# Swapping the stationary and the streamed operand in a node tensor product's contraction

**Profiler page.** One profiled execution on the slowest core, in us unless ns is written; L12 is line 12 of the kernel. 1 busy time (PEld: TensorE's weight loads), 2 busy tenths in 40 slices (PEclk: granted clock), 3 DMA queues, 4 the chain that ended last, 5 costly groups with the idle time before them and its releaser, 6 DMA issues. The chain is left out here.

```text
span 11656.1 us, 203812 instructions
## 1 busy us (share of the span) xinstructions
PE 9937.6 (85%) x46345; PEld 7619.5 (65%) x46345; DVE 8690.8 (75%) x27690; ACT 4317.7 (37%) x15356; POOL 7989.2 (69%) x7158
## 2 busy tenths in 40 slices
PE   8578787777777887787888999999988999999977
PEld 4377777776776777777777777777764444444435
DVE  0866666666666666666678888888866999999976
ACT  3000000000000000000056666666643777777752
POOL 0288888888888888888856666666634777777743
PEclk9966666666666666666667666666666999999999
DMA  6455655555555555555511111111115887888894
GB/s 181 123 113 112 113 112 113 113 112 112 112 111 111 111 113 112 112 112 112 112 33 24 23 24 23 24 23 24 23 50 150 216 216 216 217 216 217 216 144 133
DMA packets 944904, 1321.81 MB, mean 113 GB/s; under 512 B 275637, under 2 KB 762879, under 8 KB 944741
## 3 DMA queue, kind: packets, MB, share of 16 engines
q0 software_dynamic: 535008, 964.86, 41.7%
q1 hardware_dynamic: 389827, 341.33, 9.2%
q10 hardware_dynamic: 20034, 15.22, 0.5%
HBM read 849.67 MB, written 471.16 MB: 113 GB/s over the span
## 5 line engine op out<-in xcount | busy, mean ns | idle before, releaser
L1064 PE MATMUL weight<-shared 128*128 128x64 f32 (+2 forms) x16640 | 3578.1, 389 | 1094.3 <-issue 814.5
L1064 PEld LDWEIGHTS weight<-shared 128*128 128x128 f32 x16640 | 3290.9, 286 | 1331.6 <-issue 1200.7
L503 POOL DMA_INDIRECT acc<-shared,sidx x1664 | 2689.5, 1616 | 520.4 <-issue 483.9
L551 POOL DMA_INDIRECT rectab<-shared x1666 | 1705.8, 1024 | 1037.8 <-issue 1000.3
L1304 ACT ACTIVATE shared<-weight 128x160 f32<-128x160 f32 x1664 | 504.3, 303 | 5025.5 <-PE weight L1064 5025.5
L578 POOL DMA_INDIRECT arena<-ftab,zz x1856 | 1761.9, 949 | 677.0 <-issue 533.2
L493 POOL DMA_INDIRECT arena<-prodtab,gidx x1664 | 1648.0, 990 | 681.2 <-issue 423.1
L1451 ACT ACTIVATE arena<-arena,zz 128x96 f32<-128x96 f32 x5568 | 1653.6, 363 | 540.4 <-DMA arena<-ftab,zz 524.8
L797 DVE SCALAR_TENSOR_TENSOR shared<-arena,shc 128x160 f32<-128x160 f32 x1664 | 642.1, 386 | 1604.1 <-DMA arena<-prodtab,gidx 1604.0
L1064 PE MATMUL bank<-WU,zzT 128*125 128x64 f32 x8000 | 1478.7, 351 | 238.2 <-ACT zzT L1304 237.6
L1064 PEld LDWEIGHTS bank<-WU,zzT 128*125 128x125 f32 x8000 | 1422.5, 269 | 334.0 <-ACT zzT L1304 333.5
(11 more groups left out here) (189 smaller groups left out, 13784.3 us busy)
## 6 DMA issues: line engine op xcount, KB each, us to landing
acctab<-zs SPq DMA_DIRECT2D x928, 224.5 KB
arena<-ftab,zz POOLq DMA_INDIRECT x1856
rectab<-shared POOLq DMA_INDIRECT x1666
arena<-prodtab,gidx POOLq DMA_INDIRECT x1664, 3.5
acc<-shared,sidx POOLq DMA_INDIRECT x1664
prodtab<-nout POOLq DMA_DIRECT2D x50, 531.2 KB, 7.7
rectab<-zeros SPq DMA_DIRECT2D x116, 176.0 KB
zz<-rectab SPq DMA_DIRECT2D x464, 44.0 KB
```

The costliest lines, as they stand in the source:

```text
L503: pool.indirect_dma_start(acc[j % n], bass.IndirectOffsetOnAxis(ap=sidx[:, j:j + 1].bitcast(u32), axis=0), sums[:, j, 0:width], None, comp ...
L551: pool.indirect_dma_start(rectab, bass.IndirectOffsetOnAxis(ap=rows_i[:, b, t:t + 1].bitcast(u32), axis=0), recs[:, b, t, :], None).then_i ...
L1064: return nc.tensor.matmul(o, a, c, start=start, stop=stop)
```

**Timings so far.**

- median of 3 runs: 11642.14 us (11620.14 to 11709.08)
- profiled execution: 11657.7 us, span 11656.1 us
- PE busy over the span: 9937.6 us, 85%
- DVE / ACT / POOL busy: 75% / 37% / 69%
- mean granted TensorE clock: 0.738

**Reference program.**

```python
out0 = (einsum('eu,ev,uvw->ew', x0, a0, wu000)                  # 64 x 64 -> 64
        + einsum('euk,evk,uvw->ew', x1, a1, wu110) / sqrt(3)    # 32 x 32 -> 64
       ) / sqrt(fan0)
ud0, ud1 = x0 @ lu0 / sqrt(64), einsum('euk,uv->evk', x1, lu1) / sqrt(32)
x = layernorm(x + x + merge(out0 + ud0, out1 + ud1))
```

**Modification.** In each contraction the weights (128 x 64) become the stationary operand and the transposed outer products (128 x 125) are streamed, so that bank 6 holds the scalar result with features on the partitions (64 x 125). The same holds for the product with `LU0`. ScalarE copies that to `scalarT`, and TensorE transposes it back in `node_major`, together with the product with `LU1`. This is done in the next tile, behind its second group of transposes; the copy to `linear` follows there too.

```diff
+        scalarT = sb("scalarT", [S0, NP])
...
                 for c in range(4):
                     weights = WU0[:, 4 * g + c, :] if g < 8 else WU110[:, 4 * (g - 8) + c, :]
-                    last = mm(bank[6][0:NP, 0:S0], zzT[:, g % 4, NP * c:NP * (c + 1)], weights,
+                    last = mm(bank[6][0:S0, 256:256 + NP], weights, zzT[:, g % 4, NP * c:NP * (c + 1)],
                               start=g == 0 and c == 0, stop=False)
...
                     if g == 7:
                         following()
+                    if g == 1 and not (isinstance(n, int) and n == 0):
+                        node_major(n - 1, 1 - b)
                     if g > 0:
                         contract_group(n, g - 1)
-                mm(bank[6][0:NP, 0:S0], x0T, LU0[:, :], start=False)
-                mm(bank[6][0:NP, S0:D], x1T, LU1[:, :]).then_inc(c_R, 1)
+                mm(bank[6][0:S0, 256:256 + NP], LU0[:, :], x0T, start=False).then_inc(c_S, 1)
+
+            def node_major(n, b):
+                pe.wait_ge(c_Ss, n + 1)
+                plain(nc.tensor)
+                nc.tensor.transpose(bank[6][0:NP, 0:S0], scalarT[:, :], ident[0:S0, 0:S0])
+                mm(bank[6][0:NP, S0:D], xT[0:96, b, NP:2 * NP], LU1[:, :]).then_inc(c_R, 1)
 
             pipelined(pe, NT, transpose_c, tensor_product)
+            node_major(NT - 1, 1)
...
                     copy(zzT[:, g % 4, :], bank[4 + g % 2][:, 0:4 * NP]).then_inc(c_zTs, 1)
+                    if g == 0 and not (isinstance(n, int) and n == 0):
+                        linear_out(n - 1)
...
+                act.wait_ge(c_S, n + 1)
+                wait(act, c_R, n)
+                copy(scalarT[:, :], bank[6][0:S0, 256:256 + NP]).then_inc(c_Ss, 1)
+
+            def linear_out(n):
                 act.wait_ge(c_R, n + 1)
-                wait(act, c_v, 4 * (n - 1) + 1)
+                if not (isinstance(n, int) and n == 0):
+                    act.wait_ge(c_v, 4 * (n - 1) + 1)
                 copy(linear[:, :], bank[6][0:NP, 0:D]).then_inc(c_Rs, 1)
```

More of the change, by code:

```diff
@@ L235, in program @@
                                                                  sems("c_st", 2))
-        c_ga, c_gd, c_M, c_zz, c_zzs, c_Rs = sem("c_ga"), sem("c_gd"), sem("c_M"), sem("c_zz"), sem("c_zzs"), sem("c_Rs")
+        c_S, c_Ss, c_ga, c_gd, c_M, c_zz, c_zzs, c_Rs = sem("c_S"), sem("c_Ss"), sem("c_ga"), sem("c_gd"), sem("c_M"), sem("c_zz"), sem("c_zzs"), sem("c_Rs")
         c_at, c_scat, c_recA, c_recD = sems("c_at", 2), sems("c_scat", 2), sem("c_recA"), sem("c_recD")
@@ L1187, in tensor_product @@
                 pe.wait_ge(c_Ts, n + 1)
-                x0T, x1T = xT[0:S0, b, 0:NP], xT[0:96, b, NP:2 * NP]
+                x0T = xT[0:S0, b, 0:NP]
                 for half in range(2):
@@ L1415, in _ @@
             nodes(NT // 2 - 1, True)
+            linear_out(NT - 1)
             root(NT - 1)
```

**After the run.** Faster: a run takes 3.1% less time than it did.

The changed kernel takes 11345.34 us (median of 4 runs, 11327.63 to 11352.88) against 11675.61 us for the kernel before (4 runs); the ratio is 0.9693, with a 95% interval of 0.9648 to 0.9739. It is 330 us faster; the prediction had 400.

A forecast was written before the change was run, and what follows sets the result against it. TensorE at a clock of 0.67 was taken to bound the node stage, then VectorE; 4 us saved on each of 100 nodes, 400 us, gave 11,240 us, range 11,110 to 11,720.

The forecast's parts named there:

- TensorE bounds the node stage at a clock of 0.67: Node stage: TensorE busy nine tenths of the time at mean clock 0.67, about 27.8 us a node.
- A pass of 103 ns becomes one of 137 ns at full clock, 2.7 us more a tile: Node-stage contraction: 80 passes, each 34 ns dearer at equal clock, 2.7 us a node at full clock.
- The new round trip costs 0.5 us: Node stage: extra transpose and round trip through ScalarE before the first contraction group add perhaps 0.5 us.
- The longer streams hold the clock near 1.0: Node stage: longer streams hold TensorE's clock near 1.0, so a contraction costs about 11 us instead of 15.
- The rival: Node stage: clock stays 0.67, passes of 249 ns add 5.0 us a node, about 12,050 us; slower by over 1%: 0.20.
- VectorE becomes the limit, and a tile takes 23.8 us: Node stage: VectorE limits at 22.1 us a node; with round trip and lags about 23.8 us.

The follow-up runs named there:

- only the hand-over deferred: Against the kernel before: operand order unchanged, only the LU1 product and the copy to linear deferred to the next tile; 11540.83 us, ratio 0.9868.

**Why the prediction was right, and where it was off.**

**The main cause is TensorE's clock.** In the node stage the granted clock rose from 0.66 to 0.97; with it a tile fell from 27.67 to 24.24 us, and the kernel by 330 us. The swap makes the contraction dearer in clock cycles and cheaper in time. Busy time of TensorE per tile, times the mean granted clock, is its work in microseconds at full clock (each kernel's window of 6000 to 8000 us):

| kernel | clock | PE busy a tile | at full clock | tile | time |
|---|---|---|---|---|---|
| before | 0.66 | 25.3 us | 16.7 us | 27.67 us | 11686 us |
| only the hand-over deferred | 0.73 | 23.0 us | 16.8 us | 25.94 us | 11541 us |
| weights streamed twice, not swapped | 0.94 | 19.1 us | 18.0 us | 24.53 us | 11355 us |
| only the operands swapped | 0.98 | 19.8 us | 19.4 us | 24.30 us | 11368 us |
| the change | 0.97 | 19.8 us | 19.2 us | 24.24 us | 11345 us |
| the change, 12 of 17 scatters | 1.00 | 19.3 us | 19.3 us | 23.36 us | 11286 us |

The change adds 2.5 us of work a tile and takes 5.5 us of busy time off it. A run that kept the old operand order and streamed the same weights twice shows that this is the clock and not the shorter load: it keeps the loads of 125 columns, only adds streamed columns, and gains 331 us. Nor does the lower clock go with more idle time: TensorE's waits came to 168 us of the 2000 in the kernel before, none over 1.0 us, and to 366 us in the changed one. The Trainium skill ("TensorE: Matmul & The Clock Gate", section "What's actually happening") says that the throttled clock is the default and that activity releases it. These runs agree in direction: the clock rose from 0.66 to 0.94 when columns were added to each pass, while TensorE's busy share of the window fell from 92% to 78%.

Point by point:

- *TensorE bounds the node stage at a clock of 0.67.* Right: a tile fell from 27.67 to 24.24 us when its busy time fell.
- *A pass of 103 ns becomes one of 137 ns at full clock, 2.7 us more a tile.* Too high: 126 ns, against 103 with no wait ahead of a group and 115 behind one, so 0.8 to 1.8 us for the contraction; the work of the whole tile, with the new transpose in it, grew by 2.5 us. The price was read from other passes, of the edge stage, that stream 128 columns behind a load of 128. The swapped form is even so the dearer one: with the old order and 128 streamed columns a pass took 110 ns.
- *The new round trip costs 0.5 us.* About right: TensorE waited 47.1 us for the copy to `linear` in 82 tiles, 0.57 us each, and the transpose is 0.32 us more.
- *The longer streams hold the clock near 1.0.* Right: 0.97. It still falls at times: behind a stop of TensorE of 2.22 us, the passes ran at half clock. With five of GpSimd's 17 scatters left out, TensorE's longest wait for `zzT` was 0.7 us, and the clock was 1.00.
- *The rival: the clock stays at 0.67 and the kernel takes 12,050 us.* It did not happen: 0.97 and 11345 us.
- *VectorE becomes the limit, and a tile takes 23.8 us.* This is the step that failed. The 23.8 us were 22.1 us for VectorE and 1.7 us for the round trip and lags. The 22.1 us came from 30 us in which TensorE ran 182 passes, enough for 1.36 tiles, while VectorE's busy time, 28.64 us, was enough for only 1.26: VectorE is busy 22.7 to 22.9 us a tile in each of the six kernels. And the first limit over the whole stage is another engine's, GpSimd's chain of scatters, 17 a tile: it had gaps of up to 8.8 us before, has none over 0.3 us now, and fills 24.2 us. With 5 of the 17 left out, a tile takes 23.36 us, with VectorE 97% busy. The saving is thus 3.4 us a tile instead of 4, and 330 us instead of 400. That 23.8 lies so near 24.2 is in part luck: the allowance was made for lags, and the chain of scatters stood in its place.

That three kernels with 18.0, 19.2 and 19.4 us of TensorE's work end within 0.3 us of the same tile is the sign of that limit: in these kernels, at clocks of 0.94 to 0.98, TensorE no longer sets the time. GpSimd's 17 scatters with the 0.30 us between them come to 24.4 us with the weights streamed twice, 24.2 in the change and 24.3 with the operands only swapped; the tiles are 24.53, 24.24 and 24.30 us.

What stays open: the deferred hand-over alone raised the clock from 0.66 to 0.73 at the same work (16.8 us) and gained 146 us. It moves one product from the end of the tile behind the transposes of the next, so the order of TensorE's work at the border of two tiles is different, and ScalarE's wait for the last product fell from 244.0 us in 72 tiles to 3.1 in 78; which part of that moved the clock was not tried. Nor do the runs tell what in a longer stream holds the clock, only that it does so in both operand orders.

**What to carry to other kernels.**

Multiply a busy share by the granted clock before calling an engine full: TensorE, nine tenths busy at 0.66, was doing six tenths of what it could. Where the clock swings below full, compare operand orders (and even idle columns) by the clock that they hold, not by cycles alone. Then look for the next chain that fills a tile, and count its idle gaps over the whole stage: GpSimd looked free at 62% busy, but its 17 scatters, at a mean of 1.02 us and with at least 0.30 us ahead of each, already took about 22.5 us of a tile of 27.67.

**What the runs showed of the hardware beyond that.**

Most scatters take 0.96 us, but one in each tile of the changed kernel takes over 3 us. The timelines of GpSimd and VectorE, changed kernel:

```profile
7002.82 0.96 POOL L552 DMA_INDIRECT rectab<-shared  x1 [0.30 <-issue]
7004.08 3.91 POOL L552 DMA_INDIRECT rectab<-shared  x1 [0.30 <-issue]
7008.30 0.96 POOL L552 DMA_INDIRECT rectab<-shared  x1 [0.30 <-issue]
...
7028.61 3.25 POOL L552 DMA_INDIRECT rectab<-shared  x1 [0.30 <-issue]
```

```profile
7003.81 3.35 DVE L845 TENSOR_TENSOR zz<-xc,shared 125x3072 f32<-125x3072 f32 x1
...
7027.68 3.35 DVE L845 TENSOR_TENSOR zz<-xc,shared 125x3072 f32<-125x3072 f32 x1
```

Both long scatters begin while VectorE makes the vectors' outer product, and end 0.83 us after it (7007.99 behind 7007.16, 7031.86 behind 7031.03). Of the 1401 scatters that began from 6000 to 8000 us, 82 took over 2 us, at a mean of 3.55 us, one for each of the 82 tiles; before, 28 in 72 tiles, and none with 12 scatters a tile. All 82 began under that product and ended 0.82 to 0.85 us after it, and no other scatter began under it. The 164 that began under VectorE's two additions of 125 x 1024 behind it took at most 0.97 us. Without the long ones the chain would be 17 times 1.27 us, 21.6 us, by estimate. The Trainium skill ("SBUF — State Buffer", section "SBUF: two separate sides") says that GpSimd and VectorE share a pair of ports under an exclusive lock, and that GpSimd cannot write a DMA's descriptors while VectorE runs an operation in a mode that takes two ports. The ends of these scatters agree with a wait for VectorE's product; no run shows its mode, or tests the lock by itself. The delay makes GpSimd's limit depend on when in the tile its chain runs: the chain met that operation in every tile once it filled the tile.
